# Zero-padding the contraction of a router's small products from 9 to 128 rows in a top-k attention and expert block

## The edit

`rw`, `rwT`, `sel` and `b2_gb` get 128 rows (or columns) in place of 9. GpSimd writes zeros into the added part once, in three memsets early on; the loads of the later weights wait for these, as the load of `sel` fills its first 9 rows afterwards. The transpose of `rw`, the copy of it to SBUF, 52 products with `sel` and 4 with `b2_gb` then have 128 rows. The number of products is as before.

```diff
-        W = {name: sb("w_" + name, list(ap.shape)) for name, ap in w_d.items()}
+        W = {name: sb("w_" + name, [P if name == "sel" else ap.shape[0], ap.shape[1]]) for name, ap in w_d.items()}
...
-        b2_gb = sb("b2_gb", [E + 1, D])
+        b2_gb = sb("b2_gb", [P, D])
...
-        rw = sb("rw", [P, E + 1])
-        rwT = sb("rwT", [E + 1, 2, P])
+        rw = sb("rw", [P, P])
+        rwT = sb("rwT", [P, 2, P])
...
-            eng.dma_start(W[name][:, :], w_d[name]).then_inc(s[sem], 16)
+            eng.dma_start(W[name][0:w_d[name].shape[0], :], w_d[name]).then_inc(s[sem], 16)
...
+            sp.wait_ge(s["padded"], 3)
             for name in late_names:
                 load(sp, name, "w_late")
...
             pool.memset(rw[:, E:E + 1], 1.0).then_inc(s["ones"], 1)
+            pool.memset(rw[:, E + 1:P], 0.0).then_inc(s["padded"], 1)
+            pool.memset(b2_gb[:, :], 0.0).then_inc(s["padded"], 1)
+            pool.memset(W["sel"][:, :], 0.0).then_inc(s["padded"], 1)
...
                 if hi == FT:
-                    pool.tensor_tensor(b2_gb[:, :], W["b2"][:, :], gates[0:E + 1, 1, :], ALU.mult)\
+                    pool.wait_ge(s["padded"], 3)
+                    pool.tensor_tensor(b2_gb[0:E + 1, :], W["b2"][:, :], gates[0:E + 1, 1, :], ALU.mult)\
...
                 dve.wait_ge(s["ones"], 5)
+                dve.wait_ge(s["padded"], 3)
                 dve.scalar_tensor_tensor(out=rw[0:w, 0:E], in0=rexp[0:w, :], scalar=rinv[0:w, :], in1=rhit[0:w, 1, :],
...
-                act.activation(rwT[:, c % 2, 0:w], MID[0:E + 1, 0:w], ACT.Copy).then_inc(s["rwT_done"], 1)
+                act.activation(rwT[:, c % 2, 0:w], MID[:, 0:w], ACT.Copy).then_inc(s["rwT_done"], 1)
...
-                pe.transpose(MID[0:E + 1, 0:w], rw[0:w, :], ident[0:w, 0:w]).then_inc(s["rwT_full"], 1)
+                pe.transpose(MID[:, 0:w], rw[0:w, :], ident[0:w, 0:w]).then_inc(s["rwT_full"], 1)
```

More of the change, by code:

```diff
@@ L299, in build_program @@
         names = """x_first x_rest xres_loaded w_cols w_mod_1 w_mod_2 w_ident w_first w_second w_late stored
-            consts ones warmed  c_tanh c_silu mod_step wide mod_full mod_done rows_full rows_done gate_step gates_ready
+            consts ones padded warmed  c_tanh c_silu mod_step wide mod_full mod_done rows_full rows_done gate_step gates_ready
             wo_ready w2_ready xres_ready
```

## The program it belongs to

```python
# per batch element: x is 512 x 128, 16 heads of 8, 32 keys kept per query, 8 experts of 176 hidden units
h = layernorm(x) * (1 + ca) + sa
x = x + ga * attention(h)            # causal scores, top_k 32 of each row, softmax, values, Wo
h = layernorm(x) * (1 + cb) + sb
scores = softmax(h @ gate_w.T)                       # 8 experts
_, idx = top_k(scores + gate_b, 2)
rw = zeros(T, 8).at[arange(T)[:, None], idx].add(take_along_axis(scores, idx))
e  = silu((h @ w1 + b1) * (h @ w3 + b3))             # every expert, every token
y  = einsum('te,ted->td', rw, e @ w2 + b2)
z  = shared_expert(h)                                # a ninth expert, weight 1
x  = x + gb * (y + z)
```

## Where the time went without the edit

| what | value |
|---|---|
| time, median of 3 runs (lowest, highest) | 255.09 us (251.89, 255.25) |
| profiled execution: its own time, span of its slowest core (core 3) | 253.37 us, 251.6 us |
| granted clock of the cores 0 to 7 | 0.996, 0.984, 0.984, 0.966, 0.996, 0.998, 0.997, 0.998 |
| busy, share of the span: PE, DVE, ACT, POOL | 94%, 86%, 65%, 51% |
| tail products with 9 rows (`F<-rwT,w_sel`), mean of 26 | 294 ns |
| tail products with 128 rows (`pY<-w_gb,last_h`), mean of 26 | 290 ns |

### Profiler output for the unedited kernel

The page is one execution under the profiler, slowest core; times in us unless marked ns, Lnnn a source line. Parts: engine busy times, 40 slices in busy tenths (PEclk is TensorE's granted clock), DMA queues, the critical chain, the costliest instruction groups (busy, mean ns, idle before and its releaser), DMA issues. The chain is left out here.

```text
span 251.6 us, 5549 instructions; the slowest of 8 cores (245.1 to 251.6 us)
## 1 busy us (share of the span) xinstructions
PE 235.7 (94%) x1634; PEld 201.3 (80%) x1634; DVE 215.1 (86%) x867; ACT 164.1 (65%) x515; POOL 129.4 (51%) x257
## 2 busy tenths in 40 slices
PE   8998999889699999999999999999989999997996
PEld 7986787768587887787887887779968899996894
DVE  3799999999999999999999999998899993003683
ACT  2457778857559886867859788658444848553560
POOL 5606999732217681537816768727027636457000
PEclk9999999999999999999999999999985579999999
DMA  5790000000000000000000000000000000000000
GB/s 145 172 292 17 3 0 4 0 4 1 0 3 1 3 0 1 3 0 1 0 4 12 3 1 3 0 0 1 3 0 12 4 0 0 3 0 1 13 0 10
DMA packets 3635, 4.53 MB, mean 18 GB/s; under 512 B 643, under 2 KB 3213, under 8 KB 3606
## 3 DMA queue, kind: packets, MB, share of 16 engines
q1 hardware_dynamic: 3174, 3.87, 5.8%
q10 hardware_dynamic: 432, 0.31, 0.4%
HBM read 3.92 MB, written 0.26 MB: 17 GB/s over the span
## 5 line engine op out<-in xcount | busy, mean ns | idle before, releaser
L551 DVE MATCH_REPLACE8 WORK<-TOPV,WORK 128x48 f32<-128x48 f32 (+29 forms) x180 | 76.3, 430 | 0.0
L543 DVE MAX8 TOPV<-WORK 128x8 f32<-128x48 f32 (+29 forms) x180 | 70.6, 434 | 0.0
L1049 PE MATMUL pO<-VX,PT 128*128 128x128 f32 x320 | 48.9, 285 | 0.9 <-ACT PT L813 0.3
L1006 PE MATMUL pS<-KT,QB 128*128 128x128 f32 (+24 forms) x116 | 39.9, 425 | 5.5 <-ACT S L778 4.3
L1049 PEld LDWEIGHTS pO<-VX,PT 128*128 128x128 f32 x320 | 42.6, 199 | 2.3 <-ACT PT L813 2.0
L470 POOL TENSOR_TENSOR fu<-fa,fc 128x128 f32<-128x128 f32 x39 | 17.8, 456 | 42.4 <-ACT fc L880 30.4
L1037 PE MATMUL pT<-minus_ident,WORK 128*128 128x128 f32 x244 | 36.5, 281 | 0.2
L813 ACT ACTIVATE PT<-pT 128x128 f32<-128x128 f32 (+3 forms) x64 | 27.8, 434 | 12.7 <-PE pT L1037 12.3
L1037 PEld LDWEIGHTS pT<-minus_ident,WORK 128*128 128x128 f32 x244 | 32.2, 197 | 1.0 <-ACT WORK L805 1.0
L778 ACT ACTIVATE S<-pS 128x80 f32<-128x80 f32 (+29 forms) x58 | 23.3, 401 | 11.5 <-PE pS L1007 11.4
L796 ACT ACTIVATE E<-S,NMAX 128x16 f32<-128x16 f32 (+31 forms) x64 | 29.5, 508 | 1.0
(11 more groups left out here) (172 smaller groups left out, 462.5 us busy)
## 6 DMA issues: line engine op xcount, KB each, us to landing
w_w<-in_w SPq DMA_DIRECT2D x3, 832.0 KB
w_wmod_cols<-in_wmod_cols ACTq DMA_DIRECT2D x2, 128.0 KB, 3.3
xres<-in_x SPq DMA_DIRECT2D x4, 64.0 KB, 2.8
out<-osum SPq DMA_DIRECT2D x4, 64.0 KB, 1.6
xin<-in_x SPq DMA_DIRECT2D x1, 192.0 KB, 4.5
w_wmod_rows<-in_wmod_rows SPq DMA_DIRECT2D x1, 128.0 KB
xin<-in_x SPq DMA_DIRECT2D x1, 64.0 KB, 2.0
w_ident<-in_ident SPq DMA_DIRECT2D x1, 64.0 KB, 2.5
```

Of the source, the lines that this page charges most:

```text
L543: dve.max(TOPV[:, slot, k, 8 * r:8 * r + 8], src[:, slot, k, 0:n]).then_inc(s["search"], 1)
L551: dve.match_replace(out=WORK[:, slot, k, 0:n], in_to_replace=TOPV[:, slot, k, 8 * r:8 * r + 8], in_values=src[:, slot, k, 0:n], imm_value= ...
L1006: pe.matmul(bank[:, 0:wide], QB[:, j, :, :], KT[:, g, 0:wide], start=True, stop=False)
L1049: ins = pe.matmul(pO[:, VW * k:VW * k + VW], PT[:, H % 2, P * c:P * c + P], VX[:, c, k % NG, :], start=c == 0, stop=c == blocks - 1)
```

## On the chip

Change in run time: -4.1%.

| | before | changed |
|---|---|---|
| time, median (lowest to highest), us | 255.09 (251.89 to 255.25) | 243.62 (243.34 to 243.67), 4 runs |
| ratio to before, 95% interval | | 0.959 (0.950 to 0.968) |
| profiled execution: its own time, span of the slowest core, us | 253.37, 251.6 | 243.67, 241.6 |
| spans of the 8 cores in it, us | 245.1 to 251.6 | 239.6 to 241.6 |
| mean granted clock of the 8 cores | 0.966 to 0.998 | 0.999 to 1.000 |

What follows compares the result with a forecast made beforehand. TensorE with its clock was taken as the bound: core 6's end of 247.2 plus 1.8 us gave 249.0, put at 249.5 us since a fall may remain on one core; range 247.0 to 254.5 us, 8 times in 10.

Steps and rivals of the forecast that it cites:

- 9-row products take 294 ns, 128-row ones 290 ns, so the wider products cost nothing themselves, and the change brings only the clock: In the tail, by the profile's table, products take 294 ns with 9 rows, 290 ns with 128; widening itself costs nothing.
- Cores that keep their clock show where the kernel will end, 247.2 + 1.8 = 249.0 us: Whole span: without the clock's fall the slowest core ends like core 6, 4.4 us before core 3; 249.0 us in all.
- 9-row products count for little with what lowers the clock: Expert slots behind the idle time near 185 us: a guess that 9-row products hardly count and full ones keep the clock up.
- The memsets fit into GpSimd's idle time: Three early GpSimd memsets, 1,911 elements per partition, take 1.7 us and fit into a wait with 1.77 us idle.
- A fall placed elsewhere gives 261.6 us: Slower case: a second fall, long as core 3's, gives 255.1 + 6.5 = 261.6 us; slower by over 2%: 0.05.

## Afterwards

### Why the prediction missed the size of the gain

The main cause of the measured outcome: TensorE's products with `sel` had 9 rows and stood between products with 128 rows. Each excursion to them and back cost TensorE 0.39 us at full clock, and 5.7 us of this reached the end on a core that kept its clock; and behind the third chunk's routing its clock fell from 2.4 to 1.2 GHz for up to 17 us on some cores (the long fall: a mean clock under 0.975 over the span), which cost such a core another 6.5 us. Padding them to 128 rows takes away both. (These two sizes are counted from VectorE's first 80-wide match-replace, an early step of the search, to the end, as the head ahead of it scatters by 2 us.) The time fell from 255.09 to 243.62 us; padded to 96 rows it was 243.82 us, to 64 rows 251.72 us, to 32 rows 255.59 us.

- **"9-row products take 294 ns, 128-row ones 290 ns, so the wider products cost nothing themselves, and the change brings only the clock": this step failed.** Durations of overlapped instructions hide what happens between them. The two rows were of different products: the same ones that take 294 ns with 9 rows take 279 ns when padded, not 290. And the sample was the tail, where 9-row products stand in groups of up to four and only those at the borders are long. In the slots the median is 321 against 275 ns, and from start to start a slot took 1.28 against 0.89 us. The wider product isn't merely as cheap as the narrow one: it is cheaper, by the time that it and its neighbours no longer wait. The forecast had no term for it, and the measured one is 5.7 us at a kept clock (220.2 instead of 225.9 us from the first 80-wide match-replace on). Of these the tail gives 1.6 us: with 9 rows there and 128 elsewhere it was 221.8 us, and the kernel took 245.62 us. The slots give 3.5 us: with 9 rows there only, cores with a kept clock took 223.7 us. The 0.6 us left were not traced to a product; the transposes and the products with the biases, padded too, were not run alone.
- **"Cores that keep their clock show where the kernel will end, 247.2 + 1.8 = 249.0 us": close for the clock's share, wrong as a floor.** Those cores had the excursions too. With 9 rows and the idle time for the third chunk's routing filled by other products, none of 32 cores had the long fall, and the kernel still took 250.89 us, where the kernel of before took 255.32 us beside it. The long falls so account for about 4.4 us of the 11.5 us; 6 cores of that run still had short ones, the slowest of which ended 1.9 us behind the slowest core with a kept clock, so the clock's whole share was not measured. An estimate from the numbers above is 11.5 - 5.7 = 5.8 us.
- **"9-row products count for little with what lowers the clock": borne out, as far as the runs isolate it.** With 32 and 64 rows TensorE's products have the same starts, but 17 of 80 cores had the long fall with 32 rows and none of 32 with 64 rows; 38 of 80 and 17 of 32 had a fall of some length (mean clock under 0.987). With 96 rows 10 of 32 cores had a very short one, with 128 none, although the idle time ahead of the routing had grown from 0.86 to 1.20 us. What stood in that idle time also mattered: with 9 rows, six full products there took the long fall away. How much the excursions' own waits add to the falls was not isolated, since the step from 64 to 96 rows removes them and adds rows at once. Nor is it shown what singles out a core: with 9 rows, cores 3 and 5 did nearly the same up to the fall, and only core 3's clock fell.
- **"The memsets fit into GpSimd's idle time": right.** They took 1.9 us (1.48 + 0.20 + 0.19), 1.7 us were estimated, and 0.8 us of the wait was left on core 5. The first 80-wide match-replace started at 20.1 us before and at 20.5 us changed, by the median of the cores, a difference within their scatter of 2 us.
- **"A fall placed elsewhere gives 261.6 us": did not happen**; all 32 cores in four executions had a mean clock of 0.999 or more.
- The range, 247.0 to 254.5 us, was built on the clock alone: from its full removal to none. A cost outside that one mechanism could not lie in it.

VectorE works almost without a break up to 209 us, and 39 excursions of 0.39 us are 15 us of TensorE; so only part of it arrived. It arrived where TensorE was late: 2.2 us up to the end of the search, nearly all of it one 2.0 us wait of VectorE for the router's logits near 175 us, then 1.7 us up to the tail and 1.8 us in it.

### What to carry to other kernels

Where products with few contraction rows stand among full ones, pad them with zeros to 96 or 128 rows (the tail's groups, long only at their borders, suggest that putting them next to each other helps too, which was not run); judge this by start-to-start times of neighbouring products, never by the duration of one. When two causes lie on one stretch, look at a core (or a stretch) that is free of the one you know, and ask whether it too would change. Cores whose clock had not fallen before got 5.7 us faster here, and the row of starts of such a core had shown why beforehand. Where the head scatters, count the spans from a fixed instruction behind it: by whole spans core 5 gained 4.2 us and core 6 7.4 us, counted so both gained 5.7 us.

### What the runs showed of the hardware

- The cost of an excursion from 128 rows is the same for 9, 32 and 64 rows (a slot takes 1.28 us, the small product's instructions 321 to 322 ns) and absent at 96 rows (0.90 us): a step between 64 and 96 rows, not a slope.
- TensorE's busy share did not tell whether the clock would fall. From 182 to 188 us core 3 was busy 4.79 of 6 us before the change, and its clock fell from 187.2 us on; core 5 was busy 4.78 of the same 6 us, and its clock did not fall; core 3 of the changed kernel was busy only 4.22 of 6 us, and its clock did not fall either. The Trainium skill (TensorE: Matmul & The Clock Gate, Part 1) says that the gate is set "based on how busy the PE has been recently"; here the number of rows in the products, zeros included, had its part in it, as the runs with 32 and 64 rows show.
- A fall to 1.2 GHz for about 3.4 us cost nothing with 96 rows, where VectorE worked on without a break (241.1 against 241.2 us), and 1.0 us with 9 rows and the idle time filled (core 5, near 191 us). One of 7 us cost the kernel of before 2.0 us, and the long one of 17 us 6.5 us (227.9, 232.4 and, without a fall, 225.9 us from the first 80-wide match-replace on).
